# Reordering the work of one period: up block, key/value projection and first scores around the linear attention

## What was changed

In periods with both f and e, up block 0 is done in halves around the query columns, and the key/value projection in halves (by contraction chunk) around the mixed product. The first half of the first score tile is put ahead of the linear attention. VectorE takes the maximum of those scores and the division ahead of the key elu, and the low part of the keys and the second maximum ahead of the second hidden block. ScalarE makes the high part of the attended columns (cnT_hi) after the copies of keys and values, not before. One wait of the x columns, for the mixed product's split, goes.

```diff
@@ -409,14 +409,19 @@
                     last = nc.tensor.transpose(X[:, 1 + t, k * P:(k + 1) * P], q_phi[:, t, k * P:(k + 1) * P], ident[:])
                 last.then_inc(qpT_ps, 1)
 
-            def project_kv(f, a, b):
-                pe.wait_ge(cT_split, done(f))
-                if b is not None:
-                    pe.wait_ge(att_set, done(b, 2))
-                elif a is not None:
-                    pe.wait_ge(v_copied, done(a))
-                split_mm(X[0:LK, 3, 0:2 * D], lambda c, s: (cT_hi, cT_lo)[s][:, c],
-                         lambda c, m: (wkv_hi, wkv_lo)[m][:, c], KD).then_inc(kv_rows_ps, 1)
+            def project_kv(f, a, b, chunks_=range(KD)):
+                if 0 in chunks_:
+                    pe.wait_ge(cT_split, done(f))
+                    if b is not None:
+                        pe.wait_ge(att_set, done(b, 2))
+                    elif a is not None:
+                        pe.wait_ge(v_copied, done(a))
+                for c in chunks_:
+                    for s, m in ((0, 1), (1, 0), (0, 0)):
+                        last = nc.tensor.matmul(X[0:LK, 3, 0:2 * D], (cT_hi, cT_lo)[s][:, c], (wkv_hi, wkv_lo)[m][:, c],
+                                                start=(c == 0 and (s, m) == (0, 1)), stop=(c == KD - 1 and (s, m) == (0, 0)))
+                if KD - 1 in chunks_:
+                    last.then_inc(kv_rows_ps, 1)
 
             def mixing(e):
 
@@ -508,12 +513,10 @@
                 last = nc.tensor.transpose(S[0:H * QT, 0, 0:P], neg_max[:].rearrange("p h t -> p (h t)"), ident[:])
                 last.then_inc(maxT_ps, 1)
 
-            def x_columns(f, e):
+            def x_columns(f):
                 pe.wait_ge(xn_set, done(f))
                 if not is_first(f):
                     pe.wait_ge(k_split, done(f))
-                if e is not None:
-                    pe.wait_ge(mix_split, done(e))
                 rows_to_columns(X[:, 1], xn).then_inc(xT_ps, 1)
 
             def project_q(f):
@@ -613,7 +616,7 @@
                     context_columns(f, a, d, e)
                     if is_first(f):
                         query_tilt()
-                        x_columns(f, e)
+                        x_columns(f)
                         pe.wait_ge(proj_set, 1)
                 if f is None and e is not None:
                     up(0)
@@ -621,20 +624,24 @@
                     up(1, [0])
                     mixing(e)
                 elif f is not None:
+                    up(0, [0])
                     if e is not None:
                         q_phi_columns(e, a)
-                    up(0)
+                    up(0, [1])
+                    project_kv(f, a, b, [0])
                     if e is not None:
                         mixing(e)
-                    project_kv(f, a, b)
+                    project_kv(f, a, b, [1])
                     if e is not None:
+                        scores(a, b, e, 0, 0)
                         linear_attention(e, b)
                     k_columns(f, a, e)
                     up(1, [0])
                 if a is not None:
                     if is_first(a):
                         pe.wait_ge(w1_set, 1)
-                    scores(a, b, e, 0, 0)
+                    if f is None or e is None:
+                        scores(a, b, e, 0, 0)
                 up(1, [1])
                 if f is None and e is not None:
                     linear_attention(e, b)
@@ -808,8 +815,6 @@
                 if e is not None and not is_last(d):
                     gate(0)
                     mixed_high()
-                if b is not None and e is not None:
-                    attended_high()
                 if f is not None:
                     if is_first(f):
                         normalise_x()
@@ -829,7 +834,7 @@
                 if is_last(d):
                     gate(2)
                     mixed_high()
-                if b is not None and e is None:
+                if b is not None:
                     attended_high()
                 if e is None:
                     gate(0)
@@ -1147,6 +1152,16 @@
                     V.scalar_tensor_tensor(out=k_phi[:, ring(f)].rearrange("p k q -> p (k q)"),
                                            in0=k_phi[:, ring(f)].rearrange("p k q -> p (k q)"), scalar=-1.0,
                                            in1=X[:, 0, 0:KD * LK], op0=ALU.add, op1=ALU.max).then_inc(k_phi_set, 1)
+
+                def key_low():
+                    dve.wait_ge(k_hid, done(f, KD))
+                    if is_first(f):
+                        dve.wait_ge(bk_loaded, BK_COUNT)
+                    for c in range(KD):
+                        last = V.scalar_tensor_tensor(out=k_lo[:, c], in0=X[:, k_bank(f), c * LK:(c + 1) * LK],
+                                                      scalar=cols[:, 1, c:c + 1], in1=k_hi[:, c].bitcast(F32), op0=ALU.add,
+                                                      op1=ALU.subtract)
+                    last.then_inc(k_split, 1)
 
                 def context_low():
                     dve.wait_ge(cT_hid, done(f))
@@ -1185,6 +1200,10 @@
                 if e is not None:
                     dve.wait_ge(mix_hid, done(e))
                     lo_part(mix_lo[:], X[0:LK, 1, LQ:2 * LQ], mix_hi[:]).then_inc(mix_split, 1)
+                merged = f is not None and e is not None
+                if merged:
+                    maxima(a, 0, 0)
+                    division(e)
                 if f is not None and b is not None:
                     keys_elu()
                 if is_last(d):
@@ -1192,24 +1211,20 @@
                     last_hidden_lo(d, 1)
                 if d is not None and not is_last(d):
                     hidden(d, 0)
-                if e is not None:
+                if merged:
+                    key_low()
+                    maxima(a, 0, 1)
+                elif e is not None:
                     division(e)
                 if is_last(d):
                     residual_out(e)
-                if a is not None:
+                if a is not None and not merged:
                     maxima(a, 0, 0)
                     maxima(a, 0, 1)
                 if d is not None and not is_last(d):
                     hidden(d, 1)
-                if f is not None:
-                    dve.wait_ge(k_hid, done(f, KD))
-                    if is_first(f):
-                        dve.wait_ge(bk_loaded, BK_COUNT)
-                    for c in range(KD):
-                        last = V.scalar_tensor_tensor(out=k_lo[:, c], in0=X[:, k_bank(f), c * LK:(c + 1) * LK],
-                                                      scalar=cols[:, 1, c:c + 1], in1=k_hi[:, c].bitcast(F32), op0=ALU.add,
-                                                      op1=ALU.subtract)
-                    last.then_inc(k_split, 1)
+                if f is not None and not merged:
+                    key_low()
                     if b is None:
                         keys_elu()
                 if b is not None:
```

## The program it belongs to

```python
qn = _layer_norm(Q, ln_q_g, ln_q_b)
q = (qn @ Wq + bq).reshape(B, Lq, H, DH).transpose(0, 2, 1, 3)
k = (KV @ Wk + bk).reshape(B, Lkv, H, DH).transpose(0, 2, 1, 3)
v = (KV @ Wv + bv).reshape(B, Lkv, H, DH).transpose(0, 2, 1, 3)
attn = softmax(einsum('bhqd,bhkd->bhqk', q, k) / sqrt(DH))
x = Q + (einsum('bhqk,bhkd->bhqd', attn, v) merged @ Wo + bo)
h = _layer_norm(x, ln_ff_g, ln_ff_b)
x = x + silu(h @ W1 + b1) @ W2 + b2
# layer 1: query = x, key = value = context
Q_phi, K_phi = elu(query), elu(key)
Z = 1.0 / (einsum('bnd,bd->bn', Q_phi, K_phi.sum(axis=1)) + 1e-6)
x = query + einsum('bnd,bde->bne', Q_phi, einsum('bnd,bne->bde', K_phi, value)) * Z[..., None]
out = _layer_norm(x, gamma, beta)
```

## The kernel as it stood

| what | value |
|---|---|
| time, median of three | 881.89 us (879.42 to 883.3) |
| the profiled execution: time, span | 882.51 us, 880.7 us |
| TensorE matmul busy (share of span) | 845.0 us (96%) |
| VectorE, ScalarE, GpSimd busy | 685.8, 573.9, 646.0 us (78%, 65%, 73%) |
| TensorE busy from 100 to 800 us | 699.60 us of 700.00, granted clock 1.00 |
| TensorE's named waits for VectorE's q_phi (tile late, L1095) | 2.8 us in 2 waits |

### Profiler output for the unedited kernel

The page is one execution under the profiler, slowest core; times in us unless marked ns, Lnnn a source line. Parts: engine busy times, 40 slices in busy tenths (PEclk is TensorE's granted clock), DMA queues, the critical chain, the costliest instruction groups (busy, mean ns, idle before and its releaser), DMA issues.

```text
span 880.7 us, 20860 instructions
## 1 busy us (share of the span) xinstructions
PE 845.0 (96%) x7044; PEld 759.9 (86%) x7044; DVE 685.8 (78%) x1546; ACT 573.9 (65%) x1261; POOL 646.0 (73%) x1009
## 2 busy tenths in 40 slices
PE   7779999999999999999999999999999999998985
PEld 4558998999899899999899999989889999897884
DVE  4558877887888788787877877888778788887756
ACT  4526677767667766766677667766776676676541
POOL 9124587777777877777778777877877777777775
PEclk9669999999999999999999999999999999999997
DMA  8413334342333443323334342233343423333001
GB/s 226 87 40 61 65 74 84 74 84 67 67 67 74 79 84 74 78 66 64 77 70 84 73 85 71 64 67 76 76 85 73 84 66 70 66 74 62 16 1 37
DMA packets 57682, 63.64 MB, mean 72 GB/s; under 512 B 8036, under 2 KB 45030, under 8 KB 57575
## 3 DMA queue, kind: packets, MB, share of 16 engines
q1 hardware_dynamic: 56870, 61.51, 33.7%
q10 hardware_dynamic: 704, 0.79, 0.7%
HBM read 15.87 MB, written 8.39 MB: 28 GB/s over the span
## 4 chain that ended last, share of the span: by engine, by line
PE 90%; DVE 3%; DMA 2%; issue 1%; ACT 1%; SPq 1%; POOL 1%; POOLq 0%; ACTq 0%; DVEq 0%
PE X L463 20%; PE X L545 20%; PE X L335 18%; PE S L561 7%; PE X L577 7%; PE S L479 7%; PE X L377 4%; PE S L335 3%; PE S L377 2%; PE X L393 1%; DMA k_stack<-k_hi 1%; SPq L303 1%; PE X L491 1%; PE S L508 1%; DMA q_stack<-maxT_lo 1%
## 5 line engine op out<-in xcount | busy, mean ns | idle before, releaser
L1358 POOL TENSOR_TENSOR a_lo<-act_f,a_hi 128x512 fp32r<-128x512 f32 x124 | 160.3, 1293 | 21.4 <-ACT a_hi L727 17.8
L1004 DVE TENSOR_REDUCE neg_max<-S 128x8 f32<-128x960 f32 x128 | 143.9, 1148 | 38.6 <-PE S L479 38.6
L897 ACT ACTIVATE probs_all<-S 120x512 f32<-120x512 f32 x256 | 138.0, 600 | 38.3 <-PE S L561 34.6
L463 PE MATMUL X<-hT_lo,w_hi 128*128 128x256 f32 x512 | 152.4, 298 | 0.8 <-DVE S L1043 0.8
L545 PE MATMUL X<-w_lo,a_hi 128*128 128x256 f32 x512 | 149.7, 292 | 1.7 <-POOL a_lo L1358 1.6
L545 PE MATMUL X<-w_hi,a_lo 128*128 128x256 f32 x512 | 144.1, 281 | 0.0
L463 PE MATMUL X<-hT_hi,w_hi 128*128 128x256 f32 x512 | 143.9, 281 | 0.0
L545 PE MATMUL X<-w_hi,a_hi 128*128 128x256 f32 x512 | 143.6, 280 | 0.0
L463 PE MATMUL X<-hT_hi,w_lo 128*128 128x256 f32 x512 | 143.4, 280 | 0.0
L733 ACT ACTIVATE late<-X 128x512 f32<-128x512 f32 x128 | 75.8, 592 | 90.0 <-PE X L463 86.5
L1012 DVE SCALAR_TENSOR_TENSOR act_f<-late,X 128x512 f32<-128x512 f32 x128 | 87.1, 681 | 30.6 <-ACT late L733 30.3
(11 more groups left out here) (171 smaller groups left out, 2327.4 us busy)
## 6 DMA issues: line engine op xcount, KB each, us to landing
q_stack<-q_hi SPq DMA_DIRECT2D x62, 256.0 KB, 5.6
xs<-in_x_dram SPq DMA_DIRECT2D x32, 256.0 KB, 2.8
q_stack<-q_lo SPq DMA_DIRECT2D x31, 256.0 KB, 6.9
out_dram<-x_tiles SPq DMA_DIRECT2D x31, 256.0 KB, 2.2
k_stack<-k_hi SPq DMA_DIRECT2D x128, 60.0 KB, 2.5
cs<-in_ctx_dram SPq DMA_DIRECT2D x32, 120.0 KB, 2.2
k_stack<-k_lo SPq DMA_DIRECT2D x64, 60.0 KB, 2.5
act_f<-in_L_xattn_W_dram SPq DMA_DIRECT2D x1, 1024.0 KB, 5.1
```

The costliest lines, as they stand in the source:

```text
L463: last = nc.tensor.matmul(o, (w1_hi, w1_lo)[s][:, c, m * P:(m + 1) * P], (hT_hi, hT_lo)[v][:, c], start=(n == 0), stop=(n == len(parts) - 1))
L897: nc.scalar.activation(probs[:, 2 * p:2 * p + 2], S[0:LK, t_bank(p)].rearrange("k (h q) -> k h q", h=2), ACT.Exp).then_inc(probs_set, 1)
L1004: V.tensor_reduce(neg_max[:, :, t].rearrange("p (a m) -> p m a", a=2)[:, pairs], S[:].rearrange("p b n -> p (b n)").rearrange("p (m n) -> ...
L1358: G.tensor_tensor(a_lo[:, u], act_f[:, u], a_hi[:, u].bitcast(F32), ALU.subtract).then_inc(a_split, 1)
```

## Expected

TensorE was taken as the bound, busy 699.60 of 700 us. Per period: 0.2 won, 0.1 restart, up to 0.15 new wait, up to 0.15 more won; likeliest 0.12 times 28, 3.4 off 881.9: 878.5 us, range 870 to 886.

## Measured

Change in run time: -0.26%.

The changed kernel takes 880.02 us (median of 20 runs, 877.8 to 881.36), the kernel before, timed beside it, 882.34 us (20 runs). The ratio is 0.9974, with a 95% interval of 0.9967 to 0.9982: 2.3 us less, small but outside the noise.

The account below looks back on a forecast made before the run.

Parts of the forecast that it names:

- the wait for the elu: Query column transposes on TensorE wait for the elu, a gap of about 0.2 us per period that the change covers.
- the restart: Entry of the half up block behind the query columns: a new change from transposes to matmuls, costing 0.1 us per period.
- the mixed product's wait: Mixed product waits about 0.13 us for qpT_lo; kept, though up to 0.15 us more is won if it shrinks.
- the new wait: Second scores group waits for x3 scaled on ScalarE: 0 to 0.15 us per period, as a cost.
- the prediction's own contrary case: Second scores wait 0.3 us or more every period for the later scaling; ends near 888 us; slower by over 0.5%: 0.20.
- The reasons that the prediction gave for the wait: First scores' 0.45 us moved away leaves little of 0.47 us slack; cnT_hi and the maximum stand ahead of x3's scaling.
- The likeliest gain of 0.12 us: Net gain per period over all terms, about 0.12 us, times 28 periods, or 3.4 us off 881.9.
- the later cnT_hi: cnT_hi comes later to GpSimd, whose idle time later in the period absorbs it; no size given.

## Review

### Why the prediction came out in range, and where its sum was wrong

The forecast was 878.5 us, 3.4 us off, with a range of 870 to 886; the kernel takes 880.02 us against 882.34, a ratio of 0.9974 (0.9967 to 0.9982). The direction and the size were about right, but that was luck: the sum had one cost much too small and two gains left out, which nearly cancel. The fall of 0.26% lies in the band within 0.5%, to which the forecast gave a chance of 0.38, less than the 0.42 for a fall of over 0.5%, although its own 3.4 us are 0.4%.

**The main cause.** In each of 28 periods TensorE's new order wins and loses about the same. In the changed kernel's trace it saves 0.275 us at the query columns and 0.113 at the key transposes, and pays 0.078 for a second start after transposes, 0.014 more at the mixed product, 0.035 at the linear attention and 0.254 at the second scores, in all 0.388 won and 0.381 paid. With TensorE's order alone, the other engines as before, the kernel took 883.16 us, a ratio of 1.0001 (0.9989 to 1.0013). The gain that is left, about 0.1 us per period, is the wait that ended at the transpose of the scores' maximum: the two blocks there took 0.839 us before, 0.740 after, and 0.849 with TensorE's order alone. It went because VectorE takes its first maximum, its division and the key's low part in time that it used to wait for scores (its wait for them fell from 38.6 to 22.9 us over the run; with TensorE's order alone it was 33.1), and so the last maximum is early enough. What ScalarE's new order adds to this was not tried apart.

**Query columns: right, and worth little.** The prediction put the wait for the elu at 0.2 us and the restart at 0.1; they measured 0.275 and 0.08. It kept the mixed product's wait at 0.13, because its filler of 1.85 us is shorter than the 2.0 us from the query transposes to qpT_lo, the low part of the query columns; the wait was 0.145 before and 0.159 after. With the query columns ahead of the whole up block again, but all else as changed, the kernel took 877.63 us, less than the changed kernel: the wait for the elu came back, while the mixed product's wait and its slow start went.

**Second scores: the term that was mis-sized.** The second scores group waits for x3, the linear attention scaled by its division on ScalarE. The prediction saw that moving the first scores away takes nearly all the 0.47 us between x3 and the second scores, and put the new wait at 0 to 0.15 us. It measured 0.254: 0.152 of delay ahead of the scores and 0.102 in the scores' own block behind it. That is near the 0.3 us of the prediction's own contrary case, which was to end at 888. Two things were missing. First, x3 ended 1.75 us after the first key transpose before and after the change, but TensorE's own way from there to the second scores lost not only the first scores' 0.45 us but also the 0.113 us that up block 1 no longer waits, so more than the slack of 0.47 was gone. Second, the slower start behind a wait was left out, although the kernel before showed one at the mixed product (second matmul 0.22 us after the first, 0.12 where nothing waits).

The reasons that the prediction gave for the wait are not what makes it: cnT_hi stood ahead of x3 before as well, and with TensorE's order alone, cnT_hi and the maximum standing as before, the wait was the same (1.669 + 0.550 us for up block 1 and these scores, against 1.672 + 0.553). x3 stands behind the high part of the keys on ScalarE, which waits for the key columns. In the changed kernel the maximum does hold the division back, but only until x3 could start anyway (division done at 454.31, x3 from 454.34). With the division put ahead of the maximum and the x3 scaling ahead of the keys' high part, TensorE's order as in the changed kernel, the kernel took 874.58 us, ratio to the kernel before 0.9901 (0.9885 to 0.9918), and the second scores' block took 0.459 us, close to the 0.451 of the kernel before. So this wait cost more than the whole change gained.

The slow start is a weight load that no longer runs ahead. The Trainium skill, "TensorE: Matmul & The Clock Gate", section "Step-by-step: what each phase is for", says that TensorE can load weights ahead while earlier matmuls run. The traces agree. In the changed kernel (first line) the mixed product's first load starts at 450.72, 0.01 us ahead of its matmul at 450.73; with the query columns ahead of the whole up block (second line), where it waits for nothing, it starts at 450.52, 0.23 us ahead of the matmul at 450.75. In both the second load is 0.12 us ahead of its matmul:

```profile
450.72 0.18 PEld L335 LDWEIGHTS X<-qpT_lo,kp_hi 128*120 128x120 f32 x1 [0.45 <-DVE qpT_lo L996]
...
450.52 0.18 PEld L335 LDWEIGHTS X<-qpT_lo,kp_hi 128*120 128x120 f32 x1
```

**Two gains left out.** The prediction looked for waits only where the diff moved TensorE's work to. It didn't see that up block 1 waited for the value copies (0.113 us), as its start at 430.73 just behind the copy's end at 430.68 shows, nor that the maximum's transpose waited for VectorE (0.099 us). Together they are 0.21 us, close to the 0.18 by which the wait for x3 exceeded 0.075, the middle of its range. Without them the terms that it named, at their measured sizes, come to a loss: 0.275 won, 0.078, 0.014 and 0.254 paid, 0.07 us per period or 2 us slower. The likeliest gain of 0.12 us doesn't follow from its terms either: 0.2 less 0.1 less 0.075 is 0.025, and 0.12 needs most of the mixed product's wait to go, which it kept. It did rightly put the later cnT_hi at nothing: the output projection took 1.414 us before and 1.402 after.

**The halvings need the scores.** With the up block and the projection halved and the first scores left where they were, the kernel took 888.00 us, ratio 1.0069 (1.0052 to 1.0086): half a projection is too short to cover the way of the mixed product through ScalarE and VectorE, and the linear attention waits 0.39 us. The prediction didn't name this dependence.

**Periods and medians.** The change in one period, 0.106 us summed over its blocks, makes 3.0 us in 28; this is a little more than the 2.3 us between the medians (interval 1.6 to 2.9). The fill of the pipeline adds its own scatter, and in three traced executions it went with the granted clock rather than with the order of work: up to the fifth context transposes it took 95.54 us before, with granted clocks of 0.69 from 25 to 50 us and 0.73 from 50 to 75 us, and 94.49 us after, with 0.79 and 0.80. But it took 95.91 us, with 0.68 and 0.73, in the run with the division and the x3 scaling put ahead, whose order of work in the fill is the changed kernel's. Among executions with one mean granted clock, 0.976, nine of the changed kernel took 880.50 us on average and four of the kernel before, timed beside the experiments, 883.19: 2.7 us, nearer to the periods' 3.0. What is left is not explained.

### What to carry to other kernels

When TensorE issues without a break in the busy share, write down the start-to-start distance of each block and compare it with the same block where nothing waits. An excess of 0.1 us here was a wait or the slow start behind one; the waits of the weight loads can tell whose, and all of them belong in the sum, also those that the diff doesn't touch. Work moved ahead as filler leaves a hole where it stood: check what finishes in that hole, count in every wait ahead of it that goes as well, and move the producers on the other engines too. Before an in-order engine gets a new order, ask what stands behind each operation that can wait, as a maximum ahead of a small elu cost 13.4 us of waits when the first scores were put back behind half of up block 1 (912.39 us).

### What was not expected of the hardware

A wait of 0.15 us ahead of a matmul group cost about 0.1 us more behind it: the second scores' block took 0.553 us against 0.451, the mixed product's 0.806 against 0.712 where it didn't wait. A change from transposes to matmuls cost about 0.08 us even with all operands there (an up half behind transposes took 0.79 us, behind matmuls 0.71). Both go with the lead of the first weight load. Where that load started 0.11 us ahead of its matmul (output projection, changed kernel), the second matmul followed the first by 0.12 us; with a lead of 0.07 (linear attention behind scores) by 0.16, of 0.03 (up blocks behind transposes) by 0.20, and with none (mixed product behind its wait) by 0.22. None of this shows in the busy share, which was 699.60 and 699.78 us of 700.
